# Eight-core transformer layer pair: third maximum subtracted ahead of the first denominators, weight products in one bank, context products around the output product

## The chip, the cores and the metric

The kernel runs on the 8 cores of one Trainium2 chip. Each core computes one of the 8 batch elements by itself; no core waits for another. The metric is the device time in microseconds (us) of the slowest core, as the median of several runs. TensorE (PE) multiplies, with its weight loads shown apart (PEld); VectorE is DVE, ScalarE is ACT, GpSimd is POOL, and SyncE (SP) issues most DMAs. Lines such as L590 are lines of the kernel before.

## The reference

One core's `x` is 128 tokens of 128 features; its context is 120 rows of 128 features. Four residual layers follow each other:

```python
x = x + L0_xattn(ctx, ctx, layernorm(x))       # 16 heads of 8, softmax over 120 keys, Wo, bo
x = x + L0_ffn(layernorm(x))                   # 2 shared experts, top 4 of 16 routed experts, gelu
x = x + L1_xattn(layernorm(x), ctx, mask)      # one head of 128, masked, Wq Wk Wv Wo with biases
x = x + L1_ffn(layernorm(x))                   # three fast-feedforward nets q, k, v, then attention
```

Everything is float32. The kernel folds weights on the chip where it can. In the first attention the value and output weights become one product (`cvo`, from Wv and Wo and a centring matrix `cen`). In the second attention the scores are `x2 · aK`, where `aK` is the product of the centred query weights `aqc` and the keys `kT1`; the query bias gives a second product `cB`. Both depend on the context and weights alone, not on `x`.

## The kernel before, in words

Each engine has one instruction list written by hand; semaphores are the only order between engines. PSUM has eight banks, reused under many names. The part that the change touches runs in this order.

First attention, 16 heads in 4 groups of 4. `scores()` (L576) makes 4 score tiles in banks 4 to 7; DVE reduces each to a negated maximum `negmax` (L431). `scoresT()` (L583) makes the same scores transposed in banks 0 to 3, and `less_max(j)` (L590, four bf16 products) subtracts group j's maximum there. ACT takes the exponential `probT` of each group (L327, four of them). `denominators(j)` and `values(j)` (both L598, helper `sums`) then multiply by ones and by the context: these products use 32 columns of the array each (the fourth argument, `tile_position`), while all others near them use it whole. DVE inverts the denominators (`rden`, L439) and scales the values to `onT` (L442), and the output product `X1 = onT · cvoc` (L666) and its transpose (L667) end the attention. `warm(n)` (L566) issues n products on a zero tile, whose results nobody reads.

Around this stand products that don't depend on the attention: `cvo` (L650, copied to `cvoT` by DVE) and its centring (L655, copied to `cvoc`); the residual's products with `xb` (L646, L647, L656); `aqc` (L663, copied by ACT at L332); keys and values of the second attention (L669, two products, copied by ACT at L342); `aK` and `cB` (L689, L690, copied by ACT at L348).

Second layer: the row's mean square (`square` on ACT, L338) goes to POOL's power (`rstd`, L237), then PE spreads `rstd` over a bank (`spread`, L571, RB1) and DVE makes the normalised `x1nT` (L404). Meanwhile PE computes router logits (L672) and one group of expert products from the not yet normalised stream (L680, two 128x128 products of two passes each). On DVE the logits' maximum (L447), `lshift` (L450) and a memset (L451) come ahead of `x1nT`. Then the expert products (L680), the gate, gelu, and the down products (L709) follow, up to `x2` (L485).

POOL splits the leaf biases of the fourth layer into three bf16 parts (`lpart`, L279 to L289) in the first attention's time; the third takes 1.00 us, from 13.66, and is used at L775, near the end of the program.

Of the kernel before, what the change touches and what calls it, by code (L numbers as in the profile page):

```python
# [16 lines left out]
ALU = mybir.AluOpType  # L17
ACT = mybir.ActivationFunctionType
# [12 lines left out]
RAW = 2  # L31
# [15 lines left out]
CX_T, CX_G, CX_END = 0, 120, 124  # L47
B_WV, B_WO, B_CTX = 0, 128, 256
# [10 lines left out]
def build(nc: bass.Bass, x, packx, packk, packb, packc, half, mask, maskT, up0, down0, w1, w2, leafb, out):  # L59
    stack = ExitStack()  # L60
    with stack:
# [132 lines left out]
        DEN, O, CVO_P, CTXP = bank[4:8]  # L194
        X1, XT1, LOG, RB1, UP, GATE, Y1 = bank[0], bank[1], bank[2], bank[3], (bank[5], bank[6], bank[4], bank[2], bank[4]), bank[3], bank[1]
# [37 lines left out]
        def _(pool):  # L233
            def rstd_of(i):

                pool.wait_ge(s_ve, i)
                pool.tensor_tensor(rstd[:, i:i + 1], ve[:, i:i + 1], minushalf[:, :], ALU.pow).then_inc(s_r, 1)  # L237
# [50 lines left out]
            pool.wait_ge(s_leaf, 5)  # L288
            pool.tensor_tensor(lpart[2][:, :, :], lres0[:, :, :], lres[:, :, :], ALU.add).then_inc(s_leaf, 1)  # L289
# [3 lines left out]
            rstd_of(1)  # L293
# [7 lines left out]
            pool.tensor_tensor(cmask[:, :], cmask0[:, :], mneg[:, :], ALU.add).then_inc(s_mk, 1)  # L301
            rstd_of(2)
# [13 lines left out]
        def _(act):  # L316
# [14 lines left out]
            act.wait_ge(s_aqp, 1)  # L331
            act.activation(aqc[:, :], CVO_P[:, 256:256 + D], ACT.Copy).then_inc(s_cpr, 1)  # L332
# [14 lines left out]
            act.wait_ge(s_cp, 4)  # L347
            act.activation(aK[:, :], CTXP[:, 0:S2], ACT.Copy).then_inc(s_cpr, 1)  # L348
            act.activation(cB[:, :], CTXP[:, 128:128 + S2], ACT.Copy).then_inc(s_cpr, 1)

# [48 lines left out]
        def _(dve):  # L399
# [35 lines left out]
            dve.tensor_copy(cvoT[:, :], CVO_P[:, 0:D]).then_inc(s_cvoT, 1)  # L435
            dve.wait_ge(s_cvop, 2)
            dve.tensor_copy(cvoc[:, :], CVO_P[:, 128:128 + DM]).then_inc(s_cvoc, 1)
# [124 lines left out]
        def _(pe):  # L562
            def warm(count, where=bank[7], cols=512):

                for _ in range(count):
                    pe.matmul(where[:, 0:cols], zero[:, :].broadcast_to([128, 128]), zero[:, :].broadcast_to([128, cols]), start=True,  # L566
                              stop=True, skip_group_check=True)
# [34 lines left out]
            def denominators(j):  # L602

                pe.wait_ge(s_p, j + 1)
                if j == 0:
                    pe.wait_ge(s_op, 1)
                last = sums(j, DEN, onepad)
                if j == GROUPS - 1:
                    last.then_inc(s_den, 1)

            def values(j):

                last = sums(j, O, vpad)
                if j == GROUPS - 1:
                    last.then_inc(s_pv, 1)
# [24 lines left out]
            warm(5, DEN, 128)  # L640
            less_max(1)
            warm(3, DEN, 128)
# [5 lines left out]
            less_max(2)  # L648
            pe.wait_ge(s_pb, 16)
            pe.matmul(CVO_P[:, 0:D], pb[:, B_WO:B_WO + 128], pb[:, B_WV:B_WV + 128], start=True, stop=True).then_inc(s_cvop, 1)  # L650
            less_max(3)
            denominators(1)
            denominators(2)
            pe.wait_ge(s_cvoT, 1)
            pe.matmul(CVO_P[:, 128:128 + DM], cvoT[:, :], cen[:, :], start=True, stop=True).then_inc(s_cvop, 1)  # L655
            pe.matmul(XT1[:, 0:T], cen[:, 0:D], xb[:, :], start=True, stop=False, skip_group_check=True)  # L656
            denominators(3)
            pe.wait_ge(s_vp, 1)
            for j in range(GROUPS):
                values(j)  # L660
            pe.wait_ge(s_cvoc, 1)
            pe.wait_ge(s_pc, 16)
            pe.matmul(CVO_P[:, 256:256 + D], pc[:, C_AQ:C_AQ + 128], cen[:, 0:D], start=True, stop=True).then_inc(s_aqp, 1)  # L663
            warm(3, WARM0, 128)
# [3 lines left out]
            for i, w in ((0, C_AK), (1, C_AV)):  # L668
                pe.matmul(CTXP[:, i * 128:i * 128 + S2], pc[:, w:w + 128], pk[:, CX_T:CX_T + S2], start=True, stop=True  # L669
                          ).then_inc(s_cp, 1)  # L670
            pe.wait_ge(s_xcT, 1)
            pe.matmul(LOG[:, 0:EXPERTS], xcT[1][:, :], pc[:, C_RT:C_RT + EXPERTS], start=True, stop=True).then_inc(s_lg, 1)  # L672
            def moe_up(i, src):
# [5 lines left out]
                for c in range(c0, c1):  # L679
# [8 lines left out]
            pe.wait_ge(s_cpr, 3)
            pe.matmul(CTXP[:, 0:S2], aqc[:, :], kT1[:, :], start=True, stop=True).then_inc(s_cp, 1)  # L689
            pe.matmul(CTXP[:, 128:128 + S2], pc[:, C_BQ:C_BQ + 1].broadcast_to([128, 128]), kT1[:, :], start=True, stop=True  # L690
                      ).then_inc(s_cp, 1)
# [210 lines left out]
```

## Time and profile before

| | us |
|---|---|
| median of 3 runs | 46.19 |
| lowest, highest | 46.09, 46.52 |
| profiled execution, slowest core | 46.5 |
| its span on that core (core 1) | 44.8 |
| spans of the 8 cores | 43.0 to 44.8 |
| PE busy in the span | 38.9 (87%) |
| DVE, ACT, POOL busy | 23.5, 18.5, 19.1 |

The span runs from a core's first to last instruction; the remaining 1.7 us of the profiled execution lie around it. A start time in a row of the timeline is in us from the span's start. A row with x4 merges four instructions: its length goes from the first's start to the last's end.

### The profile page before, as it was taken

How to read it: one execution, taken by the hardware profiler on the slowest of the kernel's cores; microseconds unless marked ns; L12 is line 12 of the kernel's file. 1: busy time of each engine (PE TensorE's matmuls, PEld its weight loads, DVE VectorE, ACT ScalarE, POOL GpSimd, SP SyncE). 2: the span in 40 equal slices, each digit the busy share in tenths (PEclk: the TensorE clock that was granted, in tenths of full speed). 3: DMA queues.
4: the chain of work that ended last, by engine and by line, in shares of the span. 5: the costliest groups of instructions: out<-in, count | busy, mean ns of one | idle time of the engine just before them, and what ended most of it. 6: DMA issues, size and time to landing. Idle time of an engine off the chain costs nothing.

```text
span 44.8 us, 983 instructions; the slowest of 8 cores (43.0 to 44.8 us)
## 1 busy us (share of the span) xinstructions
PE 38.9 (87%) x359; PEld 31.7 (71%) x359; DVE 23.5 (52%) x70; ACT 18.5 (41%) x55; POOL 19.1 (43%) x42
## 2 busy tenths in 40 slices
PE   1956999999999999999997987999999999999400
PEld 1206997558696868989992736489799999996200
DVE  1913842039702572596928341917899694941020
ACT  0920222000929925769966222000361999105200
POOL 3782097199899801329200920080018099300000
PEclk9999999999999999999999999999999999999996
DMA  0262899989469999999520000000000000000001
GB/s 0 50 126 26 209 241 242 298 251 310 107 178 377 362 340 322 340 384 340 220 81 0 0 7 0 0 0 0 0 7 0 0 0 0 0 0 0 15 3 55
DMA packets 2012, 5.48 MB, mean 122 GB/s; under 512 B 599, under 2 KB 1367, under 8 KB 1751
## 3 DMA queue, kind: packets, MB, share of 16 engines
q1 hardware_dynamic: 1863, 5.34, 39.5%
q10 hardware_dynamic: 144, 0.07, 0.6%
q8 instruction: 3, 0.05, 0.4%
q14 instruction: 2, 0.02, 0.1%
HBM read 5.35 MB, written 0.07 MB: 121 GB/s over the span
## 4 chain that ended last, share of the span: by engine, by line
PE 77%; DVE 6%; DMA 5%; issue 2%; ACT 2%; POOL 1%; DVEq 0%
PE bank L747 13%; PE bank L775 12%; PE bank L566 6%; DMA px<-in_packx 5%; PE bank L680 5%; PE bank L598 5%; PE bank L576 4%; PE bank L709 4%; PE bank L590 2%; PE bank L583 2%; PE bank L620 2%; PE bank L571 1%; POOL rstd L237 1%; DVE wqrow L413 1%; PE bank L627 1%
## 5 line engine op out<-in xcount | busy, mean ns | idle before, releaser
L566 PE MATMUL bank<-zero 128*128 128x128 f16 (+1 forms) x37 | 6.8, 325 | 1.0 <-DVE zero L406 1.0
L313 POOL TENSOR_TENSOR hid<-biased,taken 128x512 f32<-128x512 f32 x3 | 3.9, 1295 | 4.3 <-ACT biased L383 4.3
L237 POOL TENSOR_TENSOR rstd<-ve,minushalf 128x1 f32<-128x1 f32 x3 | 1.7, 568 | 8.5 <-DVE ve L512 3.3
L566 PEld LDWEIGHTS bank<-zero 128*128 128x128 f16 x37 | 3.9, 131 | 1.7 <-DVE zero L406 1.0
L383 ACT ACTIVATE biased<-bank,pc 128x128 f32<-128x128 f32 x8 | 2.3, 368 | 6.2 <-PE bank L747 6.2
L327 ACT ACTIVATE probT<-bank 120x512 f32<-120x512 f32 x4 | 2.2, 597 | 5.1 <-PE bank L590 5.1
L747 PE MATMUL bank<-x3nT,w_sb 128*128 128x128 f32 x32 | 4.2, 280 | 0.0
L747 PEld LDWEIGHTS bank<-x3nT,w_sb 128*128 128x128 f32 x32 | 3.8, 192 | 0.1
L775 PE MATMUL bank<-hid,w_sb 128*128 128x128 f32 x32 | 3.8, 277 | 0.0
L775 PEld LDWEIGHTS bank<-hid,w_sb 128*128 128x128 f32 x32 | 3.7, 192 | 0.0
L431 DVE TENSOR_REDUCE negmax<-bank 128x4 bf16<-128x480 f32 x4 | 2.4, 650 | 1.9 <-PE bank L576 1.9
L383 ACT ACTIVATE biased<-scaled,pc 128x128 f32<-128x128 f32 x8 | 2.4, 406 | 0.0
L775 PE MATMUL bank<-w_sb,hid 128*128 128x128 f32 x16 | 2.3, 276 | 0.0
L541 DVE SCALAR_TENSOR_TENSOR hid<-biased,taken 128x512 f32<-128x512 f32 x2 | 2.2, 1092 | 0.1
L747 PE MATMUL bank<-x3cT,w_sb 128*128 128x128 f32 x16 | 2.2, 281 | 0.0
L747 PEld LDWEIGHTS bank<-x3cT,w_sb 128*128 128x128 f32 x16 | 2.0, 194 | 0.2 <-issue 0.2
L709 PE MATMUL bank<-down_sb,gated 128*128 128x128 f32 x16 | 2.1, 281 | 0.0
L775 PEld LDWEIGHTS bank<-w_sb,hid 128*128 128x128 f32 x16 | 2.0, 191 | 0.0
L583 PEld LDWEIGHTS bank<-xqn,ctxpad 32*120 32x120 f32 x32 | 1.4, 223 | 0.9 <-issue 0.9
L576 PE MATMUL bank<-ctxpad,xq 32*128 32x480 f32 x8 | 2.0, 1083 | 0.0
L680 PE MATMUL bank<-x1nT,up_sb 128*128 128x128 f32 x14 | 1.9, 282 | 0.0
L709 PEld LDWEIGHTS bank<-down_sb,gated 128*128 128x128 f32 x16 | 1.9, 191 | 0.0
(210 smaller groups left out, 86.7 us busy)
## 6 DMA issues: line engine op xcount, KB each, us to landing
w_sb<-in_w SPq DMA_DIRECT2D x2, 1536.0 KB, 14.2
up_sb<-in_up SPq DMA_DIRECT2D x1, 576.0 KB, 6.3
down_sb<-in_down SPq DMA_DIRECT2D x1, 576.0 KB, 8.3
pc<-in_packc SPq DMA_DIRECT2D x1, 301.5 KB, 4.0
pb<-in_packb SPq DMA_DIRECT2D x1, 193.0 KB, 3.1
leafb_sb<-in_leafb SPq DMA_DIRECT2D x1, 192.0 KB, 4.6
half_sb<-in_half SPq DMA_DIRECT2D x1, 96.0 KB, 8.2
px<-in_packx ACTq DMA_DIRECT2D x1, 72.5 KB, 2.4
```

Of the source, the lines that this page charges most:

```text
L313: pool.tensor_tensor(hid[:, 4 * g:4 * g + 4, :], biased[:, 4 * g:4 * g + 4, :], taken_of(g), ALU.mult).then_inc(s_hp, 1)
L327: act.activation(probT[:, j, :], SCT[j][0:S2, :], ACT.Exp, scale=SCALE).then_inc(s_p, 1)
L383: last = act.activation(biased[:, k, :], src, ACT.Relu, bias=pc[:, C_B1 + k:C_B1 + k + 1])
L431: dve.tensor_reduce(negmax[:, j, :], SC[j][:, 0:PER * S2].rearrange("t (p k) -> t p k", k=S2), AX.X, ALU.max, negate=True).then_inc(s_nm, 1)
L566: pe.matmul(where[:, 0:cols], zero[:, :].broadcast_to([128, 128]), zero[:, :].broadcast_to([128, cols]), start=True, stop=True, skip_group ...
L576: pe.matmul(SC[j][:, 0:PER * S2], xq[32 * j:32 * j + 32, :], ctxpad[32 * j:32 * j + 32, :, :].rearrange("d p k -> d (p k)"), start=True, s ...
L583: pe.matmul(SCT[j][0:S2, p * T:(p + 1) * T], ctxpad[32 * j:32 * j + 32, p, :], xqn[32 * j:32 * j + 32, :], start=(p == 0), stop=False, til ...
L598: last = pe.matmul(dst[32 * p:32 * p + 32, 0:T], pad[:, at:at + 32], probT[:, j, p * T:(p + 1) * T], start=(j == 0), stop=(j == GROUPS - 1 ...
L680: last = pe.matmul(UP[i][:, (c - c0) * T:(c - c0 + 1) * T], up0_sb[:, c * 128:(c + 1) * 128], src[:, :], start=True, stop=True)
L709: last = pe.matmul(Y1[:, 0:D], gated[:, c, :], down0_sb[:, c, :], start=(i == 0 and c == c0), stop=(c == GATED - 1), skip_group_check=True)
L747: last = pe.matmul(fup(g)[:, i * T:(i + 1) * T], w1_sb[:, c * 128:(c + 1) * 128], src[:, :], start=True, stop=True)
L775: return pe.matmul(FACC[net][:, 0:128], *((w, act) if net < 2 else (act, w)), start=start, stop=stop)
```

## The change

Five things move, and nothing of the computation changes.

- `less_max(2)` stands ahead of `denominators(0)`; ahead of it stand three weight products: `cvo`, `aqc` and the keys, all now in bank 5 (`EARLY`). The fillers between the first subtractions go from 5 to 2, and the 3 ahead of `denominators(0)` go.
- The `cvo` centring product stands between `denominators(1)` and `(2)`, and `XT1`'s residual product behind `denominators(2)`.
- DVE, and not ACT, copies `aqc` and `kT1`, right behind `cvoT`.
- `aK` and `cB` are multiplied between the values and the output product; 3 fillers there go. The values of the second attention stay behind the output product. ACT copies all three there.
- PE spreads `rstd` between the two halves of the raw expert group. On POOL `rstd` 1 stands ahead of the mask steps, and the third leaf part goes behind them.

```diff
+        EARLY = bank[5]
@@ gpsimd
-            pool.wait_ge(s_leaf, 5)
-            pool.tensor_tensor(lpart[2][:, :, :], lres0[:, :, :], lres[:, :, :], ALU.add).then_inc(s_leaf, 1)
+            rstd_of(1)
             pool.wait_ge(s_mask, 16)
...
-            rstd_of(1)
...
             pool.tensor_tensor(cmask[:, :], cmask0[:, :], mneg[:, :], ALU.add).then_inc(s_mk, 1)
+            pool.wait_ge(s_leaf, 5)
+            pool.tensor_tensor(lpart[2][:, :, :], lres0[:, :, :], lres[:, :, :], ALU.add).then_inc(s_leaf, 1)
             rstd_of(2)
@@ scalar
-            act.wait_ge(s_aqp, 1)
-            act.activation(aqc[:, :], CVO_P[:, 256:256 + D], ACT.Copy).then_inc(s_cpr, 1)
...
-            for i, dst, kw in ((0, kT1, {"bias": pc[:, C_BK:C_BK + 1]}), (1, vT1, {"bias": pc[:, C_BV:C_BV + 1]})):
-                act.wait_ge(s_cp, 2)
-                act.activation(dst[:, :], CTXP[:, i * 128:i * 128 + S2], ACT.Identity, **kw).then_inc(s_cpr, 1)
+            act.wait_ge(s_cp, 4)
+            act.activation(aK[:, :], CTXP[:, 0:S2], ACT.Copy).then_inc(s_cpr, 1)
+            act.activation(cB[:, :], CTXP[:, 128:128 + S2], ACT.Copy).then_inc(s_cpr, 1)
+            act.activation(vT1[:, :], CTXP[:, 256:256 + S2], ACT.Identity, bias=pc[:, C_BV:C_BV + 1]).then_inc(s_cpr, 1)
@@ vector
             dve.wait_ge(s_cvop, 1)
-            dve.tensor_copy(cvoT[:, :], CVO_P[:, 0:D]).then_inc(s_cvoT, 1)
+            dve.wait_ge(s_aqp, 1)
+            dve.wait_ge(s_cp, 1)
+            dve.tensor_copy(cvoT[:, :], EARLY[:, 128:128 + D]).then_inc(s_cvoT, 1)
+            dve.tensor_copy(aqc[:, :], EARLY[:, 256:256 + D]).then_inc(s_cpr, 1)
+            dve.tensor_scalar(kT1[:, :], EARLY[:, 384:384 + S2], pc[:, C_BK:C_BK + 1], None, ALU.add).then_inc(s_cpr, 1)
@@ tensor
             less_max(0)
-            warm(5, DEN, 128)
+            warm(2, DEN, 128)
             less_max(1)
-            warm(3, DEN, 128)
+            pe.wait_ge(s_pb, 16)
+            pe.matmul(EARLY[:, 128:128 + D], pb[:, B_WO:B_WO + 128], pb[:, B_WV:B_WV + 128], ...).then_inc(s_cvop, 1)
+            pe.wait_ge(s_pc, 16)
+            pe.matmul(EARLY[:, 256:256 + D], pc[:, C_AQ:C_AQ + 128], cen[:, 0:D], ...).then_inc(s_aqp, 1)
+            pe.matmul(EARLY[:, 384:384 + S2], pc[:, C_AK:C_AK + 128], pk[:, CX_T:CX_T + S2], ...).then_inc(s_cp, 1)
+            less_max(2)
             denominators(0)
...
             for j in range(GROUPS):
                 values(j)
+            pe.matmul(CTXP[:, 0:S2], aqc[:, :], kT1[:, :], start=True, stop=True).then_inc(s_cp, 1)
+            pe.matmul(CTXP[:, 128:128 + S2], pc[:, C_BQ:C_BQ + 1].broadcast_to([128, 128]), kT1[:, :], ...)
             pe.wait_ge(s_cvoc, 1)
-            pe.matmul(CVO_P[:, 256:256 + D], pc[:, C_AQ:C_AQ + 128], cen[:, 0:D], ...).then_inc(s_aqp, 1)
-            warm(3, WARM0, 128)
             pe.wait_ge(s_onT, 1)
```

The instruction list of PE in the first attention, before, from the three fillers ahead of the first denominators to the values:

```order
L566 MATMUL bank<-zero 128x128 x3
L598 MATMUL bank<-probT,onepad 32x128 x4
L646 MATMUL bank<-epsrow 128x1
L647 MATMUL bank<-cen,xb 128x129
L590 MATMUL bank<-diag,negmax 120x128 x4
L650 MATMUL bank<-pb 128x128
L590 MATMUL bank<-diag,negmax 120x128 x4
L598 MATMUL bank<-probT,onepad 32x128 x8
L655 MATMUL bank<-cen,cvoT 128x129
L656 MATMUL bank<-xb,cen 128x128
L598 MATMUL bank<-probT,onepad 32x128 x4
L598 MATMUL bank<-probT,vpad 32x128 x16
```

The same place on PE now; `epsrow` and `xb` stand between rows 5 and 6 of it, as before:

```order
L643 MATMUL bank<-pb 128x128
L645 MATMUL bank<-cen,pc 128x128
L646 MATMUL bank<-pk,pc 128x120
L590 MATMUL bank<-diag,negmax 120x128 x4
L598 MATMUL bank<-probT,onepad 32x128 x4
L651 MATMUL bank<-epsrow 128x1
L652 MATMUL bank<-cen,xb 128x129
L590 MATMUL bank<-diag,negmax 120x128 x4
L598 MATMUL bank<-probT,onepad 32x128 x4
L656 MATMUL bank<-cen,cvoT 128x129
L598 MATMUL bank<-probT,onepad 32x128 x4
L658 MATMUL bank<-xb,cen 128x128
```

The denominators of groups 1 and 2 stood in one row of eight and now stand in two rows of four with a whole-array product between them and another behind them; two weight products are new in this stretch.

PE from the end of the values to the first normalised expert products, before:

```order
L663 MATMUL bank<-cen,pc 128x128
L566 MATMUL bank<-zero 128x128 x3
L666 MATMUL bank<-cvoc,onT 128x129
L667 MATMUL bank<-onT,cvoc 128x128
L669 MATMUL bank<-pk,pc 128x120 x2
L672 MATMUL bank<-pc,x1cT 128x16
L680 MATMUL bank<-x1cT,up_sb 128x128 x2
L571 MATMUL bank<-ident,rstd 128x128
L689 MATMUL bank<-kT,aqc 128x120
L690 MATMUL bank<-kT,pc 128x120
L680 MATMUL bank<-x1nT,up_sb 128x128 x5
```

And the same place now:

```order
L664 MATMUL bank<-kT,aqc 128x120
L665 MATMUL bank<-kT,pc 128x120
L669 MATMUL bank<-cvoc,onT 128x129
L670 MATMUL bank<-onT,cvoc 128x128
L671 MATMUL bank<-pk,pc 128x120
L673 MATMUL bank<-pc,x1cT 128x16
L686 MATMUL bank<-x1cT,up_sb 128x128
L571 MATMUL bank<-ident,rstd 128x128
L689 MATMUL bank<-x1cT,up_sb 128x128
L681 MATMUL bank<-x1nT,up_sb 128x128 x5
```

The two context products went ahead of the output product, and the spread of `rstd` went up by one expert product.

## Rows read from the trace of the kernel before

**Rows 1.** All cores: span and granted TensorE clock of the slowest.

```profile
core 1: 44.8 us, clock 0.991
```

**Rows 2.** Chain that ended last, core 1: start, us, what.

```profile
23.50 0.36 DVE x L485
```

**Rows 3.** Timeline, core 1, PE around the attention: start, us, what, count [idle before].

```profile
10.89 0.45 PE L566 MATMUL bank<-zero 128*128 128x128 f16 x5
11.19 0.39 PE L590 MATMUL bank<-diag,negmax 128*120 128x128 bf16 x4
...
11.74 0.43 PE L598 MATMUL bank<-probT,onepad 120*32 120x128 f32 x8
...
12.10 0.38 PE L646 MATMUL bank<-epsrow 1*128 1x1 f32 x2
...
12.73 0.39 PE L590 MATMUL bank<-diag,negmax 128*120 128x128 bf16 x4
...
12.96 0.44 PE L650 MATMUL bank<-pb 128*128 128x128 f32 x2
...
13.23 0.39 PE L590 MATMUL bank<-diag,negmax 128*120 128x128 bf16 x4
...
13.55 0.68 PE L598 MATMUL bank<-probT,onepad 120*32 120x128 f32 x16
...
14.16 0.49 PE L655 MATMUL bank<-cen,cvoT 128*128 128x129 f32 x2
...
14.49 0.39 PE L656 MATMUL bank<-xb,cen 128*128 128x128 f32 x2
...
14.80 0.43 PE L598 MATMUL bank<-probT,onepad 120*32 120x128 f32 x8
...
16.03 0.49 PE L663 MATMUL bank<-cen,pc 128*128 128x128 f32 x2
...
16.71 0.49 PE L666 MATMUL bank<-cvoc,onT 128*128 128x129 f32 x2
```

**Rows 4.** Timeline, core 1: maxima on DVE and exponentials on ACT.

```profile
9.70 2.35 DVE L431 TENSOR_REDUCE negmax<-bank 128x4 bf16<-128x480 f32 x4 [1.86 <-PE bank L576]
...
11.10 1.11 ACT L327 ACTIVATE probT<-bank 120x512 f32<-120x512 f32 x2 [4.11 <-PE bank L590]
...
13.16 1.10 ACT L327 ACTIVATE probT<-bank 120x512 f32<-120x512 f32 x2 [0.95 <-PE bank L590]
```

**Rows 5.** Timeline, core 7: first three maxima and the second subtraction.

```profile
9.46 1.79 DVE L431 TENSOR_REDUCE negmax<-bank 128x4 bf16<-128x480 f32 x3 [1.61 <-PE bank L576]
...
10.80 0.27 PE L590 MATMUL bank<-diag,negmax 128*120 128x128 bf16 x2
```

**Rows 6.** Issues of DMAs, core 3: KB, us to landing; the slowest landing of `pc`.

```profile
pc<-in_packc SPq DMA_DIRECT2D x1, 301.5 KB, 5.1
```

**Rows 7.** Timeline, core 1, DVE at the attention's end.

```profile
15.30 0.96 DVE L439 RECIPROCAL rden<-bank 128x128 f32<-128x128 f32 x1 [0.32 <-PE bank L598]
...
16.36 0.29 DVE L442 TENSOR_TENSOR onT<-bank,rden 128x128 f32<-128x128 f32 x1
```

**Rows 8.** Timeline, core 1, from the output product to the first normalised products.

```profile
17.68 0.58 POOL L237 TENSOR_TENSOR rstd<-ve,minushalf 128x1 f32<-128x1 f32 x1 [2.04 <-ACT square L338]
...
18.57 0.27 PE L571 MATMUL bank<-ident,rstd 128*128 128x128 f32 x1
...
18.70 0.06 DVE L451 MEMSET top<- 128x4 f32 x1
...
18.95 0.29 DVE L404 TENSOR_TENSOR x1nT<-x1cT,bank 128x128 f32<-128x128 f32 x1 [0.19 <-PE bank L571]
...
19.29 1.38 PE L680 MATMUL bank<-x1nT,up_sb 128*128 128x128 f32 x10
```

**Rows 9.** Core 1 by stage: stage, PE, PEld, DVE, ACT, POOL busy, granted clock, DMA.

```profile
9.70:16.70 7.00, 6.99 (x135) 5.60 (x131) 4.18 (x8) 3.83 (x7) 5.44 (x7) 1.00 0.82 276
...
23.40:28.50 5.10, 4.10 (x24) 2.44 (x23) 2.54 (x11) 1.70 (x6) 1.32 (x3) 1.00 0.00 2
```

More of the change, by code:

```diff
@@ L346, in _ @@
             act.activation(rb1[:, :], RB1[:, 0:T], ACT.Copy).then_inc(s_rb1, 1)
-            act.wait_ge(s_cp, 4)
-            act.activation(aK[:, :], CTXP[:, 0:S2], ACT.Copy).then_inc(s_cpr, 1)
-            act.activation(cB[:, :], CTXP[:, 128:128 + S2], ACT.Copy).then_inc(s_cpr, 1)
             for i, (c0, c1) in enumerate(GELUS):
@@ L434, in _ @@
             dve.wait_ge(s_cvop, 1)
-            dve.tensor_copy(cvoT[:, :], CVO_P[:, 0:D]).then_inc(s_cvoT, 1)
+            dve.wait_ge(s_aqp, 1)
[3 more added lines that the diff above has]
+            dve.tensor_scalar(kT1[:, :], EARLY[:, 384:384 + S2], pc[:, C_BK:C_BK + 1], None, ALU.add).then_inc(s_cpr, 1)
             dve.wait_ge(s_cvop, 2)
-            dve.tensor_copy(cvoc[:, :], CVO_P[:, 128:128 + DM]).then_inc(s_cvoc, 1)
+            dve.tensor_copy(cvoc[:, :], CVO_P[:, 0:DM]).then_inc(s_cvoc, 1)
             dve.wait_ge(s_den, 1)
@@ L639, in _ @@
             less_max(0)
-            warm(5, DEN, 128)
+            warm(2, DEN, 128)
             less_max(1)
-            warm(3, DEN, 128)
+            pe.wait_ge(s_pb, 16)
+            pe.matmul(EARLY[:, 128:128 + D], pb[:, B_WO:B_WO + 128], pb[:, B_WV:B_WV + 128], start=True, stop=True).then_inc(s_cvop, 1)
+            pe.wait_ge(s_pc, 16)
+            pe.matmul(EARLY[:, 256:256 + D], pc[:, C_AQ:C_AQ + 128], cen[:, 0:D], start=True, stop=True).then_inc(s_aqp, 1)
+            pe.matmul(EARLY[:, 384:384 + S2], pc[:, C_AK:C_AK + 128], pk[:, CX_T:CX_T + S2], start=True, stop=True).then_inc(s_cp, 1)
+            less_max(2)
             denominators(0)
@@ L647, in _ @@
             pe.matmul(X1[:, 1:DM + 1], xb[:, :], cen[:, :], start=False, stop=False, skip_group_check=True)
-            less_max(2)
-            pe.wait_ge(s_pb, 16)
-            pe.matmul(CVO_P[:, 0:D], pb[:, B_WO:B_WO + 128], pb[:, B_WV:B_WV + 128], start=True, stop=True).then_inc(s_cvop, 1)
             less_max(3)
             denominators(1)
+            pe.wait_ge(s_cvoT, 1)
+            pe.matmul(CVO_P[:, 0:DM], cvoT[:, :], cen[:, :], start=True, stop=True).then_inc(s_cvop, 1)
             denominators(2)
-            pe.wait_ge(s_cvoT, 1)
-            pe.matmul(CVO_P[:, 128:128 + DM], cvoT[:, :], cen[:, :], start=True, stop=True).then_inc(s_cvop, 1)
             pe.matmul(XT1[:, 0:T], cen[:, 0:D], xb[:, :], start=True, stop=False, skip_group_check=True)
@@ L658, in _ @@
             pe.wait_ge(s_vp, 1)
+            pe.wait_ge(s_cpr, 2)
             for j in range(GROUPS):
                 values(j)
+            pe.matmul(CTXP[:, 0:S2], aqc[:, :], kT1[:, :], start=True, stop=True).then_inc(s_cp, 1)
+            pe.matmul(CTXP[:, 128:128 + S2], pc[:, C_BQ:C_BQ + 1].broadcast_to([128, 128]), kT1[:, :], start=True, stop=True
+                      ).then_inc(s_cp, 1)
             pe.wait_ge(s_cvoc, 1)
-            pe.wait_ge(s_pc, 16)
-            pe.matmul(CVO_P[:, 256:256 + D], pc[:, C_AQ:C_AQ + 128], cen[:, 0:D], start=True, stop=True).then_inc(s_aqp, 1)
-            warm(3, WARM0, 128)
             pe.wait_ge(s_onT, 1)
@@ L667, in _ @@
             pe.matmul(XT1[:, 0:T], cvoc[:, 0:D], onT[:, :], start=False, stop=True, skip_group_check=True).then_inc(s_x1T, 1)
-            for i, w in ((0, C_AK), (1, C_AV)):
-                pe.matmul(CTXP[:, i * 128:i * 128 + S2], pc[:, w:w + 128], pk[:, CX_T:CX_T + S2], start=True, stop=True
-                          ).then_inc(s_cp, 1)
+            pe.matmul(CTXP[:, 256:256 + S2], pc[:, C_AV:C_AV + 128], pk[:, CX_T:CX_T + S2], start=True, stop=True).then_inc(s_cp, 1)
             pe.wait_ge(s_xcT, 1)
@@ L684, in _ @@
             pe.wait_ge(s_up0, 16)
-            moe_up(RAW, xcT[1]).then_inc(s_mraw, 1)
+            pe.matmul(UP[RAW][:, 0:T], up0_sb[:, 0:128], xcT[1][:, :], start=True, stop=True)
             pe.wait_ge(s_r, 1)
             spread(RB1, 1).then_inc(s_rb, 1)
[L688 to L691, printed above, removed]
+            pe.matmul(UP[RAW][:, T:2 * T], up0_sb[:, 128:256], xcT[1][:, :], start=True, stop=True).then_inc(s_mraw, 1)
             pe.wait_ge(s_xn, 1)
```

## The prediction

> **What bounds the kernel now.** I read the spans of the cores first, then the chain of waits, and then the timeline of one stretch instruction group by instruction group. The slowest core of the profiled execution is core 1 [rows 1]; I work on it. The chain of waits is PE for nearly the whole time from the first attention to the mixture: it ends in `x2` at 23.50 [rows 2], and everything behind `x2` keeps its code and its order, so the question is when `x2` comes. Between 9.70 and 16.70 PE is busy for 6.99 of 7.00 us [rows 9], so in the first attention an exponential that comes earlier is worth nothing by itself. What counts there is how many products PE has ahead of the last denominators, and what lies between them. ACT idles 0.95 us before the third exponential [rows 4], and the change seems to aim at that gap; but the third and fourth exponentials end at 13.16 + 1.10 = 14.26, and PE comes to the last denominators only at 14.80 [rows 3]. They were already waiting for PE.
>
> From 14.80 the path runs on without PE: the last denominators are followed by the inversion on DVE (15.30, 0.96 us), `onT` (16.36) [rows 7] and the output product at 16.71 [rows 3]. So the output product stands 1.91 us behind the start of the last denominators, and that stays.
>
> **The change, part 1: PE up to the last denominators.** I build PE's new timetable from start-to-start distances in [rows 3]. A product on float32 takes two passes. What each step costs before the next one starts:
>
> - four subtractions, then a float32 product: 12.96 - 12.73 = 0.23
> - `cvo`, then subtractions: 13.23 - 12.96 = 0.27; each further float32 product 0.22, twice the 0.11 between its passes (the row at 14.49 is 0.39 long and one pass 0.28)
> - four subtractions, then denominators: 13.55 - 13.23 = 0.32
> - one group of denominators, then a whole-array product: 12.10 - 11.74 = 0.36
> - `epsrow` and the `xb` product together: 12.73 - 12.10 = 0.63
> - a whole-array float32 product between two groups of denominators: its second pass starts 0.49 - 0.28 = 0.21 behind its first, and after the last pass's start 0.20 go by until denominators start (14.49 + 0.11 = 14.60 to 14.80). So 0.21 + 0.20 = 0.41.
>
> The start: five fillers took 11.19 - 10.89 = 0.30, so two would let `less_max(1)` start 0.18 earlier, at 11.01. It also needs the second maximum. Four reductions take 2.35 us [rows 4] and three 1.79 [rows 5], so they start about every 0.57 and one takes 2.35 - 3 x 0.57 = 0.65; the second ends at 9.70 + 0.57 + 0.65 = 10.92. From the end of the inversion's follower `onT` (16.36 + 0.29 = 16.65) to the product that waits for it 0.06 go by (16.71), and the subtraction's short weight load comes to about as much more; I put it at 11.03, a gain of 0.16.
>
> From there: weight products at 11.26, 11.53 and 11.75; `less_max(2)` at 11.97 (its maximum is there by 9.70 + 1.14 + 0.65 = 11.49); `denominators(0)` 12.29; `epsrow` 12.65; `less_max(3)` 13.28, where it was 13.23; `denominators(1)` 13.60; `cvo` centring 13.96; `denominators(2)` 14.37; `XT1` 14.73; `denominators(3)` 15.14. It was 14.80. **The last denominators start 0.34 us later.** The terms: fillers ahead of the second subtraction -0.16; three fillers and the wait for the first exponential (a gap of 0.39 between the last subtraction's start and 11.74, of which 0.15 stays, as 13.23 + 0.17 = 13.40 to 13.55 shows) -0.24; two more weight products +0.44; together +0.04. Then the split of the eight denominators: from `less_max(3)` to the last denominators it was 14.80 - 13.23 = 1.57 and is now 0.32 + 0.36 + 0.41 + 0.36 + 0.41 = 1.86, so +0.29 or 0.30. The third exponential starts at about 12.4 instead of 13.16 and the fourth at about 13.7, as before; it ends at 14.3 and still waits 0.8 us for PE.
>
> The trace shows what this split costs. Each change between 32-column and whole-array products leaves PE 0.15 to 0.20 us without a start: 13.40 to 13.55 into the denominators; out of them the last product of the x16 row starts at 13.55 + 0.68 - 0.27 = 13.96 and the next at 14.16 [rows 3]. It is so too where what PE waits for has long been there: the fourth exponential ended at 14.26, and the denominators still started 0.20 behind the pass at 14.60. There are two more such changes now. The Trainium skill says the same in "TensorEngine Tiling (Array Packing)", Tiling Modes, Key Properties: changing the tiling mode, not just the tile, drains TensorE. By that rule the trace agrees, and the rule speaks against this change; without it the timetable above would come out 0.40 us earlier.
>
> Could a change of layout cost nothing where no semaphore is waited on, as between `denominators(2)` and `XT1`? Every such change in the trace has a wait beside it, so the bound below is that both new changes are free: +0.34 - 0.40 = -0.06. The bound above comes from core 7, where the second maximum ends at 9.46 + 0.57 + 0.65 = 10.68 and `less_max(1)` starts at 10.80 anyway [rows 5]: there the fillers give back 0.02 and not 0.16, so +0.48. Core 1 is the slowest, and I take its +0.34.
>
> Two new waits stand in PE's list. `pc` lands 5.1 us after an issue near 3.6 on the slowest core [rows 6], at 8.7, three us ahead of its new use: nothing. The copies of `aqc` and `kT1` follow the last maximum (9.70 + 2.35 = 12.05) and take some 0.3 each, as the `onT` of the same size does [rows 7], so all three copies end by 13.1, two us ahead of the values: nothing. If the products came late, the inversion at 15.30 would be next in DVE's queue.
>
> **Part 2: around the output product.** The values end PE's run 1.23 us behind the start of the last denominators (14.80 to 16.03), so the two context products start at 15.14 + 1.23 = 16.37 and occupy PE for 0.21 + 3 x 0.11 = 0.54, up to 16.91. `onT` allows the output product at 16.71 + 0.34 = 17.05. So they are hidden, with 0.14 to spare; the filler product and `aqc` were hidden in the same hole. The output product stands at 17.05.
>
> **Part 3: what comes back.** The two context products no longer stand between the spread and the normalised expert products, but that gives nothing: PE waited for `x1nT` there (18.95 + 0.29 = 19.24, then PE at 19.29) [rows 8]. What gives is the earlier spread. `rstd` ends at 17.68 + 0.58 = 18.26, the spread's product started at 18.57 because two expert products stood ahead of it, and `x1nT` waited 0.19 for it. With one product ahead (free at about 18.25) it can start at about 18.37, 0.20 earlier. Next in line is DVE's own queue: the memset ends at 18.76, after which `x1nT` can start at about 18.80. **Gain 0.15 us** (between 0, if DVE's queue decides, and 0.19, the whole wait). The gate and the gelus keep their distances from `x1nT`, and ACT has its two copies out of the way earlier.
>
> **POOL.** It waited 2.04 us before `rstd` [rows 8]; the third leaf part, 1.00 us, moves behind the mask steps, where POOL has nothing to do until `x2` (23.50) is there, and its reader stands near the program's end. `rstd` 1 no longer has the mask steps ahead of it, which were done in time. Nothing on either side. If POOL were late there, `x2`'s `rstd` would be next.
>
> **The sum.** +0.34 - 0.15 = +0.19 us on core 1, so the profiled 46.5 would be 46.7. The profiled execution lies 0.3 above the median of the runs, 46.19; from that median the forecast is **46.38 us**, 0.4% slower. A measurement of this kernel can tell about 1% (0.46 us) from no change, so I call it the same.
>
> **Rivals.**
>
> *Slower: the delay is there and the return is not.* The place is `x1nT`: if DVE's `lshift` and memset, and not the spread, decide it, nothing of the 0.15 comes back, and on a core whose second maximum is late, as core 7's, the fillers give nothing either. The price is +0.48 - 0 = 0.48, so 46.67. It decides from the point where the slowest core is one of the latter kind. For it: cores 1 and 7 differ in just this by 0.14. Against it: `x1nT` did wait for the spread. Chance 0.20.
>
> *Slower: PE's clock.* Fewer fillers leave holes. The granted clock is 1.00, that is the 2.4 GHz level, in the attention, and stays there from 23.40 to 28.50 with PE idle 1.00 of 5.10 us [rows 9], so short holes don't bring it down. The Trainium skill, "TensorE: Matmul & The Clock Gate", The HAM clock gate, says idle time lets the gate fall to half rate; by that rule this change could lose far more, yet these rows show more idle time than it adds, at full clock. A fall over the 1.23 us of the last denominators and values alone (14.80 to 16.03) would double them, so 47.6. Chance 0.02.
>
> *The drains are free.* If the two new layout changes cost nothing, part 1 is -0.06, and the sum -0.21: 45.98. Against it stand the 0.20 ahead of 14.16 and of 14.80 and the 0.15 ahead of 13.55. Chance 0.13.
>
> *Faster: the attention is bound by the exponentials after all,* on the slow cores, and their end moves with the third one by up to the 0.95 us that ACT idles. But the fourth needs `less_max(3)`, which doesn't move up. With 0.5 us of it and the 0.15 this would be 45.54. Chance 0.07.
>
> **How the numbers follow.** The forecast has 0.58. The range goes from 45.98 less 0.1 to 46.67 plus 0.13, since the three runs of before already lie between 46.09 and 46.52: 45.88 to 46.80. The last case and the clock, 0.09 together, are outside. Over 1% slower begins at 46.65: half of the first rival (0.10), the clock (0.02) and what run-to-run scatter carries of the forecast past it (0.08), 0.20 in all. Over 1% faster ends at 45.73: 0.08. Within 1%: 0.72.
>
> **What would show it.** Right: four separate runs of denominators with 0.20 without a start behind each; distance from `less_max(3)` to the last denominators near 1.86; output product at the old distance of 1.91 behind them; third exponential about 0.75 earlier and the fourth not; `x1nT` 2.09 behind the output product's start, where it was 18.95 - 16.71 = 2.24. Wrong: last denominators at or ahead of their old time, fourth exponential clearly earlier, or `x1nT` at its old distance.

## The result and the profile after

The changed kernel is slower: 46.94 us (median of 20 runs, 46.38 to 47.70) against 46.15 (20 runs), ratio 1.0147, 95% interval [1.0113, 1.0181]. The forecast was 46.38 with a range up to 46.80. Two further comparisons gave 1.0129 [1.0063, 1.0195] and 1.0117 [1.0075, 1.0160]. All ratios are of undisturbed executions; the profiled one of the changed kernel (47.2 us) was disturbed, but its timeline has the same distances as that of a later, undisturbed one, so only its distances are used.

The cores reach the first subtraction, `less_max(0)`, at different times (8.8 to 10.6 us), before anything is changed. So I measure each core's **way**: from the first product of `less_max(0)` to the last instruction's end. Before, it was 34.08 to 34.14 us on all eight cores. Now it is 34.51 to 34.53 on six and 34.37 on the two whose first subtraction came latest ("late" below): there it started 0.30 and 0.39 behind the end of its maximum on DVE, on the other six 0.14 to 0.15, so on late cores DVE has a lead. In pieces, from the start of one named instruction to the start of the next (worked out before rounding, so that rows shown below can differ by 0.01):

| piece of the way | before | after, most cores | after, late cores |
|---|---|---|---|
| less_max(0) to less_max(1) | 0.54 | 0.47 | 0.39 |
| less_max(1) to less_max(3) | 2.05 | 2.29 | 2.24 |
| less_max(3) to the last denominators | 1.57 | 1.87 | 1.87 |
| last denominators to `onT` | 1.56 | 1.56 | 1.56 |
| `onT` to the output product | 0.35 | 0.44 | 0.44 |
| output product to `x1nT` | 2.25 | 2.01 | 2.01 |
| `x1nT` to `x2` | 4.55 | 4.55 | 4.55 |
| `x2` to the node product (L752, now L750) | 4.99 | 5.07 | 5.07 |
| node product to the end | 16.26 | 16.25 | 16.25 |
| the way | 34.11 | 34.52 | 34.37 |

Timeline of PE, core 2, a late one, around the attention; it answers to [rows 3]:

```profile
10.41 0.43 PE L590 MATMUL bank<-diag,negmax 128*120 128x128 bf16 x4
10.68 0.28 PE L566 MATMUL bank<-zero 128*128 128x128 f16 x2
10.79 0.38 PE L590 MATMUL bank<-diag,negmax 128*120 128x128 bf16 x4
11.02 0.44 PE L643 MATMUL bank<-pb 128*128 128x128 f32 x2
...
11.73 0.39 PE L590 MATMUL bank<-diag,negmax 128*120 128x128 bf16 x4
12.05 0.43 PE L598 MATMUL bank<-probT,onepad 120*32 120x128 f32 x8
...
13.04 0.39 PE L590 MATMUL bank<-diag,negmax 128*120 128x128 bf16 x4
13.35 0.43 PE L598 MATMUL bank<-probT,onepad 120*32 120x128 f32 x8
13.71 0.49 PE L656 MATMUL bank<-cen,cvoT 128*128 128x129 f32 x2
14.13 0.43 PE L598 MATMUL bank<-probT,onepad 120*32 120x128 f32 x8
14.48 0.49 PE L658 MATMUL bank<-xb,cen 128*128 128x128 f32 x2
14.90 0.43 PE L598 MATMUL bank<-probT,onepad 120*32 120x128 f32 x8
...
16.13 0.48 PE L664 MATMUL bank<-kT,aqc 128*128 128x120 f32 x2
16.45 0.39 PE L665 MATMUL bank<-kT,pc 128*128 128x120 f32 x2
16.90 0.46 PE L669 MATMUL bank<-cvoc,onT 128*128 128x129 f32 x2
```

The four runs of denominators stand at 12.05, 13.35, 14.13 and 14.90. From 13.04 to 14.90 it is 1.86, the forecast's distance step by step within 0.01 (0.31, 0.36, 0.42, 0.35, 0.42). The context products start at 16.13 and end at 16.84, and `onT` ends at 16.75, as these DVE rows of the same core show; yet the output product starts only at 16.90:

```profile
16.46 0.29 DVE L442 TENSOR_TENSOR onT<-bank,rden 128x128 f32<-128x128 f32 x1
...
18.86 0.06 DVE L451 MEMSET top<- 128x4 f32 x1
18.90 0.29 DVE L400 TENSOR_TENSOR x1nT<-x1cT,bank 128x128 f32<-128x128 f32 x1
```

`x1nT` starts 0.04 behind the memset's start and waits for nothing, where it waited 0.19 for the spread [rows 8]. The exponentials behave as forecast: the third starts 1.27 behind the first (12.15, and 13.16 - 11.10 = 2.06 before), and the fourth waits for its subtraction.

```profile
10.88 1.08 ACT L328 ACTIVATE probT<-bank 120x512 f32<-120x512 f32 x2 [4.24 <-PE bank L590]
12.15 0.60 ACT L328 ACTIVATE probT<-bank 120x512 f32<-120x512 f32 x1 [0.19 <-PE bank L590]
13.46 0.60 ACT L328 ACTIVATE probT<-bank 120x512 f32<-120x512 f32 x1 [0.71 <-PE bank L590]
```

On core 4, an early one, the second subtraction stands 0.48 and not 0.38 behind the first:

```profile
8.84 0.41 PE L590 MATMUL bank<-diag,negmax 128*120 128x128 bf16 x4
9.10 0.28 PE L566 MATMUL bank<-zero 128*128 128x128 f16 x2
9.32 0.43 PE L590 MATMUL bank<-diag,negmax 128*120 128x128 bf16 x4
```

Its row is 0.43 long and not 0.38: PE has stopped for the second maximum, and after the stop the second of the four products follows at 0.10 and not at 0.05.

The last piece that moved lies where no edit is. DVE's rows behind `x2`, first before (core 1, `x2` at 23.50), then after (core 2, `x2` at 23.45):

```profile
25.32 0.34 DVE L496 SCALAR_TENSOR_TENSOR s<-bank,rstd,cmask 128x120 f32<-128x120 f32 x1 [0.73 <-POOL rstd L237]
25.71 0.29 DVE L404 TENSOR_TENSOR x2nT<-x2T,bank 128x128 f32<-128x128 f32 x1
26.17 0.28 DVE L499 TENSOR_REDUCE s1max<-s 128x1 bf16<-128x120 f32 x1 [0.17 <-issue]
```

```profile
25.68 0.34 DVE L496 SCALAR_TENSOR_TENSOR s<-bank,rstd,cmask 128x120 f32<-128x120 f32 x1 [1.15 <-POOL rstd L238]
25.94 0.28 DVE L400 TENSOR_TENSOR x2nT<-x2T,bank 128x128 f32<-128x128 f32 x1
26.14 0.27 DVE L499 TENSOR_REDUCE s1max<-s 128x1 bf16<-128x120 f32 x1
```

The masked scores `s` started 1.82 behind `x2` and start 2.23 behind it, with an idle time of 1.15 put down to `rstd`, which ended when it always did. Before, a smaller stop stood two instructions later, ahead of `s1max`: 0.17, released by nothing that the profile shows ("issue"). It is gone now. So it looks like one stop that has moved up the list; the experiments below test that.

### The profile page after: what moved, and what is told of

It is laid out like the page before. It is cut to its first block, busy times and chain, and to the rows that moved or that the text cites. A ratio compares the mean times of both kernels' runs of the same rounds, so it can differ in the third digit from the quotient of the medians.

```text
span 44.6 us, 967 instructions; the slowest of 8 cores (43.4 to 44.8 us)
## 1 busy us (share of the span) xinstructions
PE 38.1 (85%) x350; PEld 31.0 (70%) x350; DVE 23.7 (53%) x72; ACT 18.1 (41%) x53; POOL 19.1 (43%) x42
## 4 chain that ended last, share of the span: by engine, by line
PE 74%; DVE 7%; DMA 5%; issue 4%; ACT 2%; POOL 1%; DVEq 0%
PE bank L745 13%; PE bank L773 12%; DMA px<-in_packx 5%; PE bank L566 5%; PE bank L598 5%; PE bank L707 4%; PE bank L681 4%; PE bank L576 3%; PE bank L590 3%; PE bank L583 2%; PE bank L620 2%; POOL rstd L238 1%; DVE wqrow L409 1%; PE bank L627 1%; PE bank L729 1%
## 5 line engine op out<-in xcount | busy, mean ns | idle before, releaser
L566 PE MATMUL bank<-zero 128*128 128x128 f16 (+1 forms) x28 | 6.0, 359 | 1.0 <-DVE zero L402 1.0
L566 PEld LDWEIGHTS bank<-zero 128*128 128x128 f16 x28 | 3.2, 140 | 1.7 <-DVE zero L402 1.0
L681 PEld LDWEIGHTS bank<-x1nT,up_sb 128*128 128x128 f32 x14 | 1.7, 191 | 0.4 <-DVE x1nT L400 0.4
```

The costliest lines, as they stand in the source:

```text
L681: last = pe.matmul(UP[i][:, (c - c0) * T:(c - c0 + 1) * T], up0_sb[:, c * 128:(c + 1) * 128], src[:, :], start=True, stop=True)
```

## The experiments

All are compared with the kernel before on the same chip. "The way" is that of the table; where cores differ, that of most of them.

**Denominators in one run again** (changed kernel):

```diff
             denominators(1)
-            pe.wait_ge(s_cvoT, 1)
-            pe.matmul(CVO_P[:, 0:DM], cvoT[:, :], cen[:, :], ...).then_inc(s_cvop, 1)
             denominators(2)
+            pe.wait_ge(s_cvoT, 1)
+            pe.matmul(CVO_P[:, 0:DM], cvoT[:, :], cen[:, :], ...).then_inc(s_cvop, 1)
```

> The changed kernel with one step undone: the centring product of cvo stands behind denominators(2) again, so the denominators of groups 1 and 2 are one run of eight. Drain theory: each change between 32-column and whole-array products costs PE 0.15 to 0.20 us, two of them go, and the distance from less_max(3) to the last denominators falls from 1.87 to about 1.57; the kernel then is 0.30 us faster than the changed one, about 0.4 us (0.8%) slower than the one before. Rival, drains hidden behind the fourth exponential or behind the inversion: the distance falls but the output product keeps its place and the time stays at +1.5% over the kernel before.

Measured: ratio 1.0013 [0.9973, 1.0054]; the way 34.20, 0.32 shorter than in the changed kernel. Timeline of its PE, core 3: from 11.75 (`less_max(3)`) to 13.29 (the last denominators) it is 1.54.

```profile
11.75 0.39 PE L590 MATMUL bank<-diag,negmax 128*120 128x128 bf16 x4
12.07 0.64 PE L598 MATMUL bank<-probT,onepad 120*32 120x128 f32 x16
12.64 0.49 PE L657 MATMUL bank<-cen,cvoT 128*128 128x129 f32 x2
12.97 0.39 PE L658 MATMUL bank<-xb,cen 128*128 128x128 f32 x2
13.29 0.43 PE L598 MATMUL bank<-probT,onepad 120*32 120x128 f32 x8
```

The split is the largest single cost of the change. The output product followed it at once: the drains weren't hidden. The distance is 0.04 shorter than the 1.57 of the kernel before. There the row of 16 was 0.68 long and not 0.64: group 2's denominators started at 13.81, just behind the third exponential's end at 13.75, and the exponential now comes earlier. So the split costs 0.33 and the earlier third exponential gives 0.04 back (the run below with the third subtraction first alone has 1.53 too). The time fell further than expected, to 0.1% and not 0.8% above the kernel before; the way alone (34.20 against 34.11) is 0.2%.

**The split alone, on the kernel before:**

```diff
             denominators(1)
-            denominators(2)
             pe.wait_ge(s_cvoT, 1)
             pe.matmul(CVO_P[:, 128:128 + DM], cvoT[:, :], cen[:, :], ...).then_inc(s_cvop, 1)
+            denominators(2)
```

> The kernel before with one step of the change alone: the centring product of cvo goes between denominators(1) and denominators(2). Drain theory: less_max(3) to the last denominators 1.87 instead of 1.57, all behind it 0.30 us later, ratio about 1.0065. Rival, the extra slowness of the changed kernel over its timeline comes from the slower cores' start or from outside the span: the same 1.0065 here in the timeline but a ratio near 1.00 or beyond 1.01.

Measured: ratio 1.0071 [1.0023, 1.0120]; the piece 1.87, the way 34.39, and nothing else moved. In its PE timeline (core 3) the third group starts 0.42 behind the centring product, `XT1` 0.36 behind the group, and the last group 0.41 behind that:

```profile
12.43 0.43 PE L598 MATMUL bank<-probT,onepad 120*32 120x128 f32 x8
12.78 0.49 PE L654 MATMUL bank<-cen,cvoT 128*128 128x129 f32 x2
13.20 0.43 PE L598 MATMUL bank<-probT,onepad 120*32 120x128 f32 x8
13.56 0.49 PE L656 MATMUL bank<-xb,cen 128*128 128x128 f32 x2
13.97 0.42 PE L598 MATMUL bank<-probT,onepad 120*32 120x128 f32 x8
```

`XT1` waits on no semaphore, and the gap ahead of it is the same as everywhere. So the change of layout costs, not the wait. The Trainium skill, "TensorEngine Tiling (Array Packing)", Key Properties, says that changing the tiling mode drains TensorE; this run agrees and prices two more changes at 0.28 to 0.30 us together (0.33 once the third exponential is out of the way).

**The spread of `rstd` alone, on the kernel before:**

```diff
-            moe_up(RAW, xcT[1]).then_inc(s_mraw, 1)
+            pe.matmul(UP[RAW][:, 0:T], up0_sb[:, 0:128], xcT[1][:, :], ...)
             pe.wait_ge(s_r, 1)
             spread(RB1, 1).then_inc(s_rb, 1)
+            pe.matmul(UP[RAW][:, T:2 * T], up0_sb[:, 128:256], xcT[1][:, :], ...).then_inc(s_mraw, 1)
```

> The kernel before with one step of the change alone: the spread of rstd stands between the two products of the raw expert group. Theory: the distance from the output product to x1nT falls from 2.24 by about 0.15 (as predicted) to 0.24 us (as the changed kernel shows), all of it reaches the end, ratio 0.9967 to 0.995. Rival, the earlier spread only helps because the two context products no longer follow it: distance falls by under 0.05.

Measured: ratio 0.9940 [0.9888, 0.9993]; output product to `x1nT` 2.04, the way 33.90. This is a gain of 0.21 though both context products still follow, so the rival falls. Its rows on core 1 (output product at 16.10):

```profile
17.74 0.29 PE L571 MATMUL bank<-ident,rstd 128*128 128x128 f32 x1
...
18.09 0.06 DVE L451 MEMSET top<- 128x4 f32 x1
...
18.14 0.29 DVE L404 TENSOR_TENSOR x1nT<-x1cT,bank 128x128 f32<-128x128 f32 x1
```

**Copies of `aqc` and `kT1` on ACT** (changed kernel, ahead of ACT's gelu table load; DVE waits for the keys' product alone):

```diff
-            dve.tensor_copy(aqc[:, :], EARLY[:, 256:256 + D]).then_inc(s_cpr, 1)
-            dve.tensor_scalar(kT1[:, :], EARLY[:, 384:384 + S2], pc[:, C_BK:C_BK + 1], None, ALU.add).then_inc(s_cpr, 1)
+            act.activation(aqc[:, :], EARLY[:, 256:256 + D], ACT.Copy).then_inc(s_cpr, 1)
+            act.activation(kT1[:, :], EARLY[:, 384:384 + S2], ACT.Identity, bias=pc[:, C_BK:C_BK + 1]).then_inc(s_cpr, 1)
```

> The changed kernel with the copies of aqc and kT1 on ACT (behind the fourth exponential) instead of DVE, so that DVE's list is as long as before. In the changed kernel the masked scores s start 2.23 us behind x2, where they started 1.82 behind it, and the fourth layer's node product 5.07 where it was 4.99. Theory of the instruction list: DVE stalls at a fixed count of its instructions while the next part of its list is fetched, and two more instructions bring that point from s1max up to s; with the copies gone from DVE s is back at 1.82 and the node product at 4.99, 0.08 us faster than the changed kernel. Rival, s waits for something else that the change moved (cmask or the third leaf part on POOL): 2.23 and 5.07 stay.

Measured: ratio 1.0101 [1.0029, 1.0172]; `x2` to the node product 4.99 to 5.00, the way 34.43. The stop is back ahead of `s1max`, and POOL's list is that of the changed kernel, so neither the mask steps nor the leaf part is to blame (core 2, `x2` at 22.38):

```profile
24.20 0.34 DVE L497 SCALAR_TENSOR_TENSOR s<-bank,rstd,cmask 128x120 f32<-128x120 f32 x1 [0.74 <-POOL rstd L238]
24.59 0.29 DVE L405 TENSOR_TENSOR x2nT<-x2T,bank 128x128 f32<-128x128 f32 x1
25.06 0.28 DVE L500 TENSOR_REDUCE s1max<-s 128x1 bf16<-128x120 f32 x1 [0.17 <-issue]
```

**Three idle memsets in DVE's list** (kernel before):

```diff
             dve.tensor_copy(cvoT[:, :], CVO_P[:, 0:D]).then_inc(s_cvoT, 1)
+            for i in range(3):
+                dve.memset(idle3[:, i:i + 1], 0.0)
```

> The kernel before with three one-column memsets more in DVE's list, behind the copy of cvoT, where DVE is idle; nobody reads them. Theory of the instruction list: DVE's stop for the next part of its list comes at a fixed count, so it moves from s1max three instructions up; s starts 2.2 us behind x2 instead of 1.82 and the node product 5.07 instead of 4.99, and the rest of the timeline stays, ratio 1.002. Rival, the count of DVE's instructions does nothing: 1.82 and 4.99.

Measured: `x2` to the node product 5.06 to 5.08 on all cores, the way 34.16 to 34.22 on six, everything else as before; ratio 1.0056 [1.0014, 1.0098], which holds the chain's 1.002. On core 3 (`x2` at 23.27) `s` starts 2.22 behind it:

```profile
25.49 0.34 DVE L499 SCALAR_TENSOR_TENSOR s<-bank,rstd,cmask 128x120 f32<-128x120 f32 x1 [1.14 <-POOL rstd L238]
25.75 0.28 DVE L405 TENSOR_TENSOR x2nT<-x2T,bank 128x128 f32<-128x128 f32 x1
25.95 0.28 DVE L502 TENSOR_REDUCE s1max<-s 128x1 bf16<-128x120 f32 x1
```

Three instructions that nobody waits for, 10 us earlier, cost 0.08 us: the stop hangs on the count of DVE's instructions. Counted from the start of the trace, with waits that have an instruction of their own, the one that stopped is DVE's 60th in each: `s1max` before and with the copies on ACT, `s` in the changed kernel and with the memsets. The memsets also bring a new tile; the run with the copies on ACT moved the stop back without one. What DVE waits for at that place no row shows; that it is the next part of its list stays a theory.

**One wait on the output product** (changed kernel):

```diff
+            pe.wait_ge(s_cvoc, 1)
             pe.matmul(CTXP[:, 0:S2], aqc[:, :], kT1[:, :], ...).then_inc(s_cp, 1)
...
-            pe.wait_ge(s_cvoc, 1)
             pe.wait_ge(s_onT, 1)
```

> The changed kernel with the wait for cvoc ahead of the context products instead of the output product, so that the output product carries one wait (for onT) and not two. In the changed kernel it starts 0.44 behind onT's start where it was 0.35. Theory of the second wait: PE then has an instruction of its own for it between onT and the weight load, 0.06 long; with it gone the distance is back at 0.35, 0.09 us faster than the changed kernel. Rival, the context products end too late: the distance stays at 0.44.

Measured: `onT` to the output product 0.35 again, with the context products where they were; ratio 1.0058 [1.0015, 1.0100]. In the trace of the changed kernel PE has an instruction of its own for the wait for `onT`, 0.05 long, between the context products and the weight load; here the weight load carries that wait itself. The way is 34.45, so 0.07 comes back and not 0.09: output product to `x1nT` is 2.03 here and 2.01 with two waits. Core 3, first DVE, then PE:

```profile
15.67 0.29 DVE L442 TENSOR_TENSOR onT<-bank,rden 128x128 f32<-128x128 f32 x1
```

```profile
15.66 0.39 PE L666 MATMUL bank<-kT,pc 128*128 128x120 f32 x2
16.02 0.49 PE L669 MATMUL bank<-cvoc,onT 128*128 128x129 f32 x2
```

**Five fillers again ahead of `less_max(1)`** (changed kernel):

```diff
-            warm(2, DEN, 128)
+            warm(5, DEN, 128)
             less_max(1)
```

> The changed kernel with five fillers instead of two ahead of less_max(1). Theory: with two, PE stops for the second maximum from DVE on most cores, and after the stop the second product comes 0.05 late; so first to second subtraction 0.47 becomes 0.54, second to fourth 2.29 becomes 2.24, and the whole way is 0.02 us longer, no change in time. Rival, the fillers keep PE's clock or the rhythm and their loss is the unexplained rest: the time falls to the 0.9% of the chain or below.

Measured: 0.54 and 2.24, the way 34.53; ratio 1.0091 [1.0041, 1.0141]. The three fillers were worth nothing to most cores: what they gave, the stop for the maximum and its restart took. The ratio is that of the way (0.42 us, 0.9%), as the rival says it would be. Whether the fillers have a part in what the chain doesn't explain stays unsettled, since the interval also holds two of the three ratios of the changed kernel.

**Third subtraction first, alone, on the kernel before:**

```diff
-            warm(5, DEN, 128)
+            warm(2, DEN, 128)
             less_max(1)
-            warm(3, DEN, 128)
+            pe.wait_ge(s_pb, 16)
+            pe.matmul(EARLY[:, 128:128 + D], pb[:, B_WO:B_WO + 128], pb[:, B_WV:B_WV + 128], ...).then_inc(s_cvop, 1)
+            less_max(2)
             denominators(0)
...
-            less_max(2)
-            pe.wait_ge(s_pb, 16)
-            pe.matmul(CVO_P[:, 0:D], pb[:, B_WO:B_WO + 128], pb[:, B_WV:B_WV + 128], ...).then_inc(s_cvop, 1)
```

> The kernel before with one part of the change alone: cvo (in the other bank) and then less_max(2) stand ahead of denominators(0), with 2 fillers ahead of less_max(1) and none ahead of the denominators; aqc, the keys, the context products and the one run of eight denominators stay as before. By the start-to-start distances the last denominators start 0.24 us earlier for the three fillers and the wait for the first exponential, 0.02 to 0.16 for the first fillers and 0.04 for the wait for the third exponential: 0.30 to 0.43 in all, ratio 0.9935 to 0.991. Rival, the fourth exponential or the cvoT copy takes the place of what is removed: the last denominators move by under 0.15, ratio 0.997 or more.

Measured: the way 33.86, 0.25 shorter: less than expected, because `less_max(1)` and `less_max(2)` both stop for their maxima. The times are inconclusive: the ratio, from only four executions of it, is 1.0073 [1.0014, 1.0132], while both medians are equal (46.33 and 46.34) and the mean over all cores' spans is 0.14 shorter (43.69 against 43.83).

**That and the spread:**

> The same as the one before with the spread of rstd between the two products of the raw expert group. The two gains lie in a row on PE's path and add: 0.30 to 0.43 plus 0.21, ratio 0.989 to 0.986. Rival, what comes earlier waits for a DMA (the transposed mask for ACT ahead of square, or the expert weights): the output product keeps its gain but a wait on ACT or PE behind it takes 0.2 or more back on some cores.

Its edit is that of the run just shown and that of the spread of `rstd` alone, together, on the kernel before. Measured: 45.99 against 46.34, ratio 0.9921 [0.9865, 0.9977]; the way 33.66, the sum of the two gains (0.25 and 0.21, 34.11 - 0.46 = 33.65). It beats both kernels; the ratio rests on only two executions of it, but the mean over all cores' spans agrees (43.48 against 43.83). Its PE on core 1:

```profile
10.87 0.43 PE L591 MATMUL bank<-diag,negmax 128*120 128x128 bf16 x4
11.14 0.44 PE L644 MATMUL bank<-pb 128*128 128x128 f32 x2
11.43 0.43 PE L591 MATMUL bank<-diag,negmax 128*120 128x128 bf16 x4
11.80 0.43 PE L599 MATMUL bank<-probT,onepad 120*32 120x128 f32 x8
```

The third subtraction's row at 11.43 is 0.43 long, the sign of the stop. No DMA took anything back: output product to `x1nT` is 2.04 on all cores.

**Three steps undone together** (changed kernel; the edits are those shown for each):

> The changed kernel with three of its steps undone together: the denominators of groups 1 and 2 in one run, the copies of aqc and kT1 on ACT, and the wait for cvoc off the output product. Each alone gave 0.32, 0.08 and 0.09 us on a core's way from the first subtraction to the end (34.52 in the changed kernel, 34.11 before). If they are independent, the way is 34.03 us, 0.08 shorter than before, ratio 0.998. Rival, they overlap (the earlier values run into ACT's copies or into the context products): above 34.11, ratio over 1.00.

Measured: ratio 1.0022 [0.9979, 1.0066]; the way 34.03 to 34.05 on four cores, 33.87 and 33.91 on the two late ones, and 34.42 and 34.46 on two whose last piece, node product to the end, was 0.4 longer. The three costs are independent.

**The changed kernel once more, twice** (no edit):

> The changed kernel, once more, on the chip of the next three. Its timeline is 0.26 to 0.41 us longer per core than before (0.6 to 0.9%), while its time was 1.5% longer. If the chain from the first subtraction on is the whole cost, the ratio comes out at 1.006 to 1.011 here; if the slowest core pays something more than its chain (outside the span, at the start, in the final store), it stays at 1.0147 or so, clear of 1.011, and the excess shows in the mean over all cores' spans or in what lies around them.

> The changed kernel for the third time, on another occasion. Two comparisons gave 1.0147 and 1.0129, while the way from the first subtraction to the end is longer by 0.41 us on most cores (0.9%). If the excess is scatter of the slowest of eight cores, this one has room to fall to 1.009 and the three agree with about 1.01; if it is real, it comes out at 1.013 or more again, with a mean over all cores' spans that is up by 0.35 to 0.4 only.

Measured: 1.0129 and 1.0117 as above; the second lies between its two expectations and decides for neither. The way was 34.50 to 34.55 on seven cores in the first of the two; in the second it was 34.50 to 34.54 on four, 34.39 to 34.40 on three late ones, and 34.65 on one. The mean over all cores' spans was 44.20 in the comparison of the section on the result, 44.29 and 44.16 in these two (one execution of 51.58 us left out), against 43.83 to 43.87 in the kernel before: +0.32 to +0.45, where the ways explain 0.26 to 0.41. By the ratios the time of the slowest core rose by 0.5 to 0.7.

A part of the difference lies where the way doesn't reach. An execution's time less its longest span was 1.67 to 1.87 us in all 92 executions of the kernel before whose spans were kept. In 13 of the 39 of the changed kernel it was over 1.9, up to 2.80; the means of the three comparisons are 1.93, 1.78 and 1.88 against 1.76. With one wait on the output product, and with five fillers, it stayed at or under 1.77 in all 12 executions each; with the denominators in one run it was over 1.9 in 3 of 12, with the copies on ACT in 3 of 6. With one wait and with five fillers the ratios are also no larger than the ways explain (0.34 us is 0.7%, 0.42 us is 0.9%). What causes it isn't shown.

## Why the prediction was wrong

- **PE's timetable up to the last denominators** forecast +0.34 from three terms. The split, +0.29 or 0.30, was right to the hundredth; it is 0.33 less the 0.04 that the earlier third exponential gives back, so an earlier exponential was not quite "worth nothing". The fillers' term, -0.16, was taken from core 1 and held there: late cores give 0.54 - 0.39 = 0.15. But six cores of eight gave 0.07 and paid 0.05 again for the restart. I had this as the upper bound (core 7, 0.02) and took the other end for the sum because core 1 was the slowest. Core 1 was a late core in that one execution, and which cores are late changes from one to the next. From the first subtraction to the last denominators it is +0.47 on most cores (0.47 + 2.29 + 1.87 = 4.63 against 4.16), near that bound of 0.48; on late cores it is +0.32 (4.50 against 4.18), near the forecast.
- **Part 2, "so they are hidden", with the output product at its old distance** failed. The context products were hidden, as the run with one wait shows; but the edit left two waits on one product, and I read the diff for work and not for where its waits land. The order of the waits was there to be read. Output product +0.09, of which 0.07 reaches the end.
- **Part 3** had the mechanism right and its size too small: 0.21 for the spread alone and not 0.15, since `x1nT` starts 0.04 behind the memset's start and doesn't wait for its end.
- **"Everything behind `x2` keeps its code and its order"** was true and no reason. Two more instructions, and one more wait with an instruction of its own, in DVE's list put a stop of DVE where it is on the path: +0.08.
- **POOL, `pc`, the copies' time, the exponentials** cost nothing, as said.
- **The rival "the drains are free"** took 0.40 off for the two new changes of layout, while the timetable has only 0.29 for the split. With 0.29 part 1 would be +0.05 and not -0.06. The drains were not free, so nothing else hangs on it.

So the sum on most cores was +0.47 + 0.09 - 0.24 + 0.08 = 0.40 against a forecast of 0.19. The 0.21 between them: part 1 was 0.13 too low, mostly by the fillers and the restart; the second wait (0.09) and DVE's stop (0.08) were absent from the sum; and the return was 0.09 larger than forecast.

That is 0.9%. The measured 1.2 to 1.5% holds 0.1 to 0.3 us more, of which 0.02 to 0.17 lies around the spans, as shown above. The rest, and the cause of both, I can't settle. One thing that lengthens single cores at random is the final store: in the run with five fillers it landed after 3.2 us on core 2 and after 1.6 on core 3, and that core alone had a way of 36.20. It isn't shown that the change makes such cases more frequent. The rival "the delay is there and the return is not" gave 46.67 for another reason: the return came in full. The granted clock was 1.00 from 9.70 to 28.50 on core 2, and from 28.50 to the end its mean was 0.97 both before (core 1) and after, with the last piece of the table unchanged, so the clock had no part in the way:

```profile
9.70:16.90 7.20, 7.14 (x129) 5.67 (x121) 4.29 (x10) 3.95 (x8) 3.21 (x4) 1.00 0.91 270
16.90:23.40 6.50, 6.11 (x49) 5.70 (x50) 4.06 (x19) 4.54 (x14) 3.94 (x8) 1.00 0.86 302
23.40:28.50 5.10, 3.86 (x23) 2.36 (x22) 2.32 (x10) 1.69 (x6) 1.33 (x3) 1.00 0.02 5
```

## What to carry to other kernels

Where PE is the path, keep products of one tile layout together: here an earlier start for ScalarE gave 0.04 us, and cutting a run of them in two cost 0.33. Read from a diff not only which work moves but on which instruction each wait ends up, and put waits that are long satisfied on an earlier instruction than the one that waits for the critical result. Sum a change on a typical core and on the slowest, not on the slowest of one execution alone. When an instruction is added to an engine's list, look for a stop far behind it that has moved.

## What the runs showed of the hardware

- A second wait, for a result that had long been there, on the PE product that waits for `onT` cost 0.09 us on its start against one wait (0.44 and 0.35), 0.07 at the end.
- After a stop on a semaphore the second bf16 product of a group followed at 0.10 and not at 0.05 us.
- DVE stopped at its 60th instruction in four kernels, whichever that was: three memsets of one column moved the stop and cost 0.08 us far behind them. The profile puts this idle time down to the last semaphore (`rstd`), or to "issue".
- Entering or leaving the 32-column layout left PE 0.15 to 0.20 us without a start, with or without a wait beside it.
